# Loading the first feed-forward weights ahead of seven contexts, with the summary weights in another buffer and batch 0's summary row spread by a product

### What does this kernel compute?

```python
# layer 1: one summary row per batch, from the context alone
x1 = kv @ W_in.T + b_in                     # kv: 8 x 361 x 512
states = scan(s = K * s + x1_t)             # K = sigmoid(decay)
summary = mean(states @ W_out.T + b_out)    # over the 361 steps; all linear
x = x + layernorm(layernorm(x) + summary) * gamma + beta
# layer 2: feed-forward with ternary weights and rows rounded to 8 bits
wq = clip(round(w / mean(|w|)), -1, 1)      # one scale for the whole of w1, one for w2
h = gelu(quant(rmsnorm(layernorm(x)) * gamma_f) @ w1q.T)
x = x + quant(h) @ w2q.T
# layer 3: attention with 16 heads over keys and values of the context
k, v = ctx @ wk.T + bk, ctx @ wv.T + bv
# layer 4: eight experts of which each row takes two
```

### Which lines change?

The loads are put in another order: w1's four pieces come right behind wk and wv, ahead of contexts 1 to 7; W_in, W_out, the rows x and the norm vectors follow. W_in and W_out now land in the buffer `ahead`, which held half of w2; so w2's first two pieces take the places of w1's, as those are made ternary, and its last two take W_in's and W_out's places once the products have read them. Batch 0's summary row is spread over 100 partitions by a product into a PSUM bank instead of a trip through DRAM. EARLY goes from 17 to 14: batch 0 has six chunks beside it instead of five, the last batch five instead of three. ScalarE copies the first two batches' values out of PSUM, in place of VectorE; the row statistics of batches 1 to 7 and the cutting of w2's last two pieces move back on VectorE. The cut diff:

```diff
+        winS, woutS = ahead[:, 0], ahead[:, 1]
...
-            if w and c < 2:
-                return ahead[:, c]
-            at = 2 * NT * VW + (c - 2 * w) * WP
+            if w and c > 1:
+                return ahead[:, c - 2]
+            at = 2 * NT * VW + c * WP
...
-        EARLY = 17
+        EARLY = 14
...
-            at = EARLY + 1 + 5 * b
+            at = EARLY + 1 + 5 * b + (b > 0)
             if b == B - 1:
                 return range(at, B * KV), (), (), ()
-            return range(at, at + 2), (at + 2,), (at + 3,), (at + 4,)
+            n = 2 + (b == 0)
+            return range(at, at + n), (at + n,), (at + n + 1,), (at + n + 2,)
...
+            for c in range(NW):
+                sp.dma_start(stage(0, c), w1[c]).then_inc(sem(f"stage_in{c}"), 16)
             for b in range(1, B):
                 sp.dma_start(ctx(b), ctxT[b]).then_inc(sem(f"ctx_in{b}"), 16)
+            sp.dma_start(winS, win).then_inc(sem("win_in"), 16)
+            sp.dma_start(woutS, wout).then_inc(sem("wout_in"), 16)
+            sp.dma_start(boutB, b_out.partition_broadcast(B)).then_inc(sem("wout_in"), 16)
             for rows in S_PARTS:
-                sp.dma_start(XR[rows], x[rows]).then_inc(sem(f"ctx_in{B - 1}"), 16)
-            sp.dma_start(w1s[:], win).then_inc(sem("win_in"), 16)
-            sp.dma_start(w2s[:], wout).then_inc(sem("wout_in"), 16)
-            sp.dma_start(boutB, b_out.partition_broadcast(B)).then_inc(sem("wout_in"), 16)
-            for c in range(NW):
-                sp.dma_start(stage(0, c), w1[c]).then_inc(sem(f"stage_in{c}"), 16)
-            for c in range(2):
-                sp.dma_start(stage(1, c), w2[c]).then_inc(sem(f"ahead_in{c}"), 16)
+                sp.dma_start(XR[rows], x[rows]).then_inc(sem("x_rows_in"), 16)
             for t, src in ((gamma0B, gamma0), (beta0B, beta0), (gammafB, gammaf)):
                 for rows in S_PARTS:
                     sp.dma_start(t[rows, :], src.partition_broadcast(rows.stop - rows.start)).then_inc(sem("vec_in"), 16)
+            for c in range(2):
+                sp.wait_ge(sem("ternary"), c + 1)
+                sp.dma_start(stage(1, c), w2[c]).then_inc(sem(f"stage_in{c}"), 16)
+            for c in range(2):
+                sp.wait_ge(sem("pe_once"), c + 2)
+                sp.dma_start(stage(1, c + 2), w2[c + 2]).then_inc(sem(f"ahead_in{c}"), 16)
             sp.wait_ge(sem("summ_ready"), 1)
             sp.dma_start(summ_dram, summ).then_inc(sem("scratch_out"), 16)
             sp.wait_ge(sem("scratch_out"), 16)
-            sp.dma_start(summB[0:S], summ_dram[0].partition_broadcast(S)).then_inc(sem("summ_in"), 16)
-
-            for c in range(2, NW):
-                sp.wait_ge(sem("ternary"), c - 1)
-                sp.dma_start(stage(1, c), w2[c]).then_inc(sem(f"stage_in{c - 2}"), 16)
 
...
-                sp.wait_ge(sem("summ_used"), after(b))
+                if b > 1:
+                    sp.wait_ge(sem("summ_used"), after(b))
                 sp.dma_start(summB[0:S], summ_dram[b].partition_broadcast(S)).then_inc(sem("summ_in"), 16)
...
             norm_ffn(0)
+            g.wait_ge(sem("mv_all"), B)
+            rsqrt(rs0[0:S, 1:B], mv0[0:S, 1:B, 1], rs0[0:S, 1:B], LN_EPS, "rs_all", 2, B - 1).then_inc(sem("rs_all"), 1)
...
-            for q in range(KC):
-                copy_keys(q)
+            def copy_values(q):
+
+                b, c = divmod(q, KV)
+                c -= KC
+                act.wait_ge(sem("v_mm"), after(b * NT + c + 1))
+                act.copy(vs(b)[0:TC, c * VW:(c + 1) * VW], ps[0:TC, bank_of(q), :]).then_inc(sem("v_copied"), 1)
+
             for c in range(NW):
                 weight_sum(0, c)
-                copy_keys(KV + c)
+                copy_keys(c)
             act.wait_ge(sem("w_scale"), 1)
             for c in range(NW):
                 round_chunk(0, c)
-            for c in range(NT):
-                act.wait_ge(sem("v_mm"), after(NT + c + 1))
-                act.copy(vs(1)[0:TC, c * VW:(c + 1) * VW], ps[0:TC, bank_of(KV + KC + c), :]).then_inc(sem("v_copied"), 1)
-            for c in range(NW):
-                if c:
-                    copy_keys(2 * KV + c - 1)
-                weight_sum(1, c)
+                if c < NT:
+                    copy_values(KC + c)
+            copy_keys(KV)
+            copy_keys(KV + 1)
+            weight_sum(1, 0)
+            copy_keys(KV + 2)
+            weight_sum(1, 1)
+            weight_sum(1, 2)
+            copy_keys(KV + 3)
+            weight_sum(1, 3)
+            copy_values(KV + KC)
+            copy_values(KV + KC + 1)
 
...
+            act.wait_ge(sem("w_scale"), 2)
+            round_chunk(1, 0)
             rows_turned(0)
+            copy_values(KV + KC + 2)
+            round_chunk(1, 1)
             copy_keys(EARLY)
-            act.wait_ge(sem("w_scale"), 2)
-            for c in range(NW):
-                round_chunk(1, c)
             for b in range(B):
...
+                if not b:
+                    for c in range(2, NW):
+                        round_chunk(1, c)
...
-            pe.wait_ge(sem("ctx_in1"), 32)
-            for q in range(KC, KV):
+            pe.wait_ge(sem("ctx_in1"), 16)
+            chunk(KC)
+            weight_total(0)
+            for q in range(KC + 1, KV + 2):
                 chunk(q)
             pe.wait_ge(sem("kvw"), KC * B)
             pe.wait_ge(sem("win_in"), 16)
             for m in range(KC):
                 for k in range(KC):
-                    mm = pe.matmul(ps[:, 7, m * B:(m + 1) * B], w1s[:, k * D + m * P:k * D + (m + 1) * P], kvw[:, k, :],
+                    mm = pe.matmul(ps[:, 7, m * B:(m + 1) * B], winS[:, k * D + m * P:k * D + (m + 1) * P], kvw[:, k, :],
                                    start=(k == 0), stop=(k == KC - 1))
             mm.then_inc(sem("pe_once"), 1)
-            chunk(KV)
+            chunk(KV + 2)
             pe.wait_ge(sem("xm"), 1)
             pe.wait_ge(sem("wout_in"), 32)
             for k in range(KC):
-                mm = pe.matmul(ps[0:B, 6, :], xm[:, k, :], w2s[:, k * D:(k + 1) * D], start=(k == 0), stop=(k == KC - 1))
+                mm = pe.matmul(ps[0:B, 6, :], xm[:, k, :], woutS[:, k * D:(k + 1) * D], start=(k == 0), stop=(k == KC - 1))
             mm.then_inc(sem("pe_once"), 1)
-            for q in range(KV + 1, KV + KC):
+            chunk(KV + 3)
+            pe.wait_ge(sem("summ_ready"), 1)
+            pe.matmul(ps[0:S, 6, :], ident[0:B, 0:1].to_broadcast([B, S]), summ, start=True, stop=True)\
+              .then_inc(sem("pe_once"), 1)
+            for q in range(KV + KC, EARLY - 1):
                 chunk(q)
-            weight_total(0)
-            for q in range(KV + KC, EARLY):
-                chunk(q)
-            pe.wait_ge(sem("summ_ready"), 1)
+            weight_total(1)
+            chunk(EARLY - 1)
 
             def turn_rows_in(b):
                 pe.wait_ge(sem("xqb"), b + 1)
...
                                       identb[0:S, 0:S])
                 mm.then_inc(sem("t1"), 1)
 
-            weight_total(1)
+            pe.wait_ge(sem("summ_used"), after(1))
...
-            for b in range(B):
-                summary_sums(b)
-            row_stats(0, 3)
-            copy_values(KC)
-            row_stats(3, 6)
-            copy_values(KC + 1)
-            row_stats(6, B)
-            copy_values(KC + 2)
 
...
+            summary_sums(0)
+            summary_sums(1)
+            w_scale(0)
+            for b in range(2, B):
+                summary_sums(b)
+            for c in range(3):
+                ternary(0, c)
+            dve.wait_ge(sem("pe_once"), 2)
             dve.tensor_tensor(xm[:], ps[:, 7, 0:KC * B].rearrange("p (k b) -> p k b", k=KC),
                               biases[:, 2, :].unsqueeze(2).to_broadcast([P, KC, B]), ALU.add).then_inc(sem("xm"), 1)
-            dve.wait_ge(sem("pe_once"), 2)
+            dve.wait_ge(sem("x_rows_in"), 32)
+            row_stats(0, 1)
+            ternary(0, 3)
+            dve.wait_ge(sem("pe_once"), 3)
             dve.wait_ge(sem("wout_in"), 32)
             dve.tensor_tensor(summ, ps[0:B, 6, :], boutB, ALU.add).then_inc(sem("summ_ready"), 1)
...
-                dve.wait_ge(sem("summ_in"), 16 * b + 16)
-                dve.scalar_tensor_tensor(out=y[0:S], in0=xr, scalar=rs0[0:S, b:b + 1], in1=summB[0:S],
+                if b:
+                    dve.wait_ge(sem("summ_in"), 16 * b)
+                else:
+                    dve.wait_ge(sem("pe_once"), 4)
+                dve.scalar_tensor_tensor(out=y[0:S], in0=xr, scalar=rs0[0:S, b:b + 1],
+                                         in1=summB[0:S] if b else ps[0:S, 6, :],
                                          op0=ALU.mult, op1=ALU.add).then_inc(sem("summ_used"), 1)
                 dve.wait_ge(sem("summ_used"), after(b + 1))
                 chr_(dve.bn_stats(st6[0:S], y[0:S]), True)
...
+                if not b:
+                    dve.wait_ge(sem("scratch_out"), 16)
```

(45 more changed lines are left out.)

### What did one profiled run look like?

The page is one execution under the profiler, slowest core; times in us unless marked ns, Lnnn a source line. Parts: engine busy times, 40 slices in busy tenths (PEclk is TensorE's granted clock), DMA queues, the critical chain, the costliest instruction groups (busy, mean ns, idle before and its releaser), DMA issues.

```text
span 660.0 us, 10081 instructions
## 1 busy us (share of the span) xinstructions
PE 553.8 (84%) x3342; PEld 341.3 (52%) x3342; DVE 360.5 (55%) x989; ACT 267.8 (41%) x611; POOL 194.6 (29%) x237
## 2 busy tenths in 40 slices
PE   4889695999999999869998998998840699999980
PEld 2454343545555555436766776676630455555540
DVE  4453777667676685267778677777353222222210
ACT  1027771412222232158988677775310122222220
POOL 1010303123123321143446455542705021221220
PEclk9969986999999999979999899896755799999996
DMA  8994770322231200130533123312513245445425
GB/s 324 298 419 119 253 235 0 128 94 70 93 129 51 93 1 0 61 111 13 189 99 111 54 58 111 100 57 83 159 45 103 66 82 96 77 86 97 75 39 131
DMA packets 32663, 72.74 MB, mean 110 GB/s; under 512 B 4042, under 2 KB 19434, under 8 KB 30562
## 3 DMA queue, kind: packets, MB, share of 16 engines
q1 hardware_dynamic: 28198, 63.48, 29.6%
q0 software_dynamic: 4416, 8.63, 8.1%
HBM read 46.40 MB, written 27.33 MB: 112 GB/s over the span
## 4 chain that ended last, share of the span: by engine, by line
PE 59%; DVE 19%; DMA 7%; issue 5%; POOL 4%; ACT 4%; SPq 1%; POOLq 0%; DVEq 0%; ACTq 0%
PE ps L818 9%; PE ps L1123 8%; PE ps L1109 8%; PE ps L812 7%; PE ps L893 4%; DMA w1s<-in_win 4%; PE ps L952 4%; PE ps L876 4%; PE ps L1055 3%; DVE sN L1449 2%; PE ps L944 2%; PE ps L965 2%; ACT hTe L781 1%; POOL g L497 1%; DVE VS L1190 1%
## 5 line engine op out<-in xcount | busy, mean ns | idle before, releaser
L812 PE MATMUL ps<-CT,wkS 128*128 128x364 f32 x224 | 77.8, 501 | 9.3 <-DMA wkS<-in_wk 9.3
L728 ACT ACTIVATE pE<-sN,nmx 100x361 f32<-100x361 f32 x128 | 77.7, 607 | 6.2 <-DVE nmx L1449 6.1
L818 PE MATMUL ps<-wvS,CT 128*121 128x512 f32 x168 | 77.0, 607 | 0.0
L1449 DVE CUSTOM_DVE_ANT_0 sN<-ps,maskS 100x361 f32<-100x361 f32 x128 | 62.0, 531 | 11.3 <-PE ps L944 5.8
L952 PE MATMUL ps<-ident,pE 100*121 100x100 f32 x384 | 63.2, 294 | 1.3 <-ACT pT L719 1.1
L606 POOL DMA_INDIRECT sums_out<-yb,backI x20 | 31.1, 1554 | 109.7 <-ACT yb L791 105.7
L952 PEld LDWEIGHTS ps<-ident,pE 100*121 100x121 f32 x384 | 51.9, 200 | 21.5 <-issue 20.2
L812 PEld LDWEIGHTS ps<-CT,wkS 128*128 128x128 f32 x224 | 44.7, 204 | 35.6 <-issue 14.8
L1123 PE MATMUL ps<-VS,hTe 118*128 x120 | 56.7, 609 | 5.5 <-ACT hTe L781 5.5
L719 ACT COPY pT<-ps 121x300 f32<-121x300 f32 x128 | 51.8, 404 | 22.5 <-PE ps L952 22.3
L1574 DVE TENSOR_TENSOR hb<-ps,b1B 128x352 f32<-128x352 f32 x20 | 10.5, 524 | 88.2 <-PE ps L1109 88.2
(11 more groups left out here) (248 smaller groups left out, 958.5 us busy)
## 6 DMA issues: line engine op xcount, KB each, us to landing
slots_in<-zeros SPq DMA_DIRECT2D x8, 1848.0 KB, 8.9
VS<-in_w SPq DMA_DIRECT2D x6, 1024.0 KB, 30.1
CT<-in_ew SPq DMA_DIRECT2D x8, 704.0 KB
VS<-in_ew SPq DMA_DIRECT2D x8, 672.0 KB
xin<-slots_in SPq DMA_DIRECT2D x20, 264.0 KB, 2.8
CT<-in_ctxT SPq DMA_DIRECT2D x7, 728.0 KB, 11.9
ahead<-in_w SPq DMA_DIRECT2D x2, 1024.0 KB, 34.0
summB<-summary_rows SPq DMA_DIRECT2D x8, 200.0 KB
```

The lines of the kernel that those rows point to most:

```text
L728: act.activation(pE[0:S, q, 0:T], sN[0:S, q, 0:T], ACT.Exp, scale=-1.0, bias=nmx[0:S, h_:h_ + 1], accum_out=sums[0:S, j, h_:h_ + 1]).then_ ...
L812: mm = pe.matmul(ps[:, at, 0:TP], wkS[:, k, m * P:(m + 1) * P], ctx(b)[:, k * TP:(k + 1) * TP], start=(k == 0), stop=(k == KC - 1))
L818: mm = pe.matmul(ps[0:TC, at, :], ctx(b)[:, k * TP + c * TC:k * TP + (c + 1) * TC], wvS[:, k, :], start=(k == 0), stop=(k == KC - 1))
L1449: dve.tensor_tensor_reduce(out=sN[0:S, q, 0:T], in0=ps[0:S, q, 0:T], in1=maskS[0:S, j, 0:T], scale=-1.0, scalar=3.4e38, op0=ALU.add, op1=A ...
```

### How long did it take before?

| what | before |
|---|---|
| median time | 660.88 us |
| profiled execution: its time, its span | 661.93 us, 660.0 us |
| TensorE busy, whole span | 553.8 us (84%) |
| VectorE busy | 360.5 us (55%) |
| ScalarE busy | 267.8 us (41%) |
| share of the chain that ended last: TensorE, VectorE, DMA | 59%, 19%, 7% |
| granted TensorE clock, mean | 0.913 |
| last product of batch 0's feed-forward ends | 116.43 us |
| last row update of the first stage (VectorE, L1283) ends | 276.0 us |

### Did it help?

New time over old: 0.9888, so faster.

The changed kernel takes 655.07 us (median of 20 runs, 649.51 us the fastest) against 661.11 us of the kernel before (20 runs on the same chip). The ratio is 0.9888, with a 95% interval of 0.9863 to 0.9912; on 661.11 us that is 7.4 us (5.8 to 9.1). The medians are of all runs, while the ratio leaves out disturbed ones, among them four of the changed kernel (659.7 to 1393.2 us), without which its median is 653.8 us.

What follows compares the result with a forecast made beforehand. TensorE was taken to bound the first stage, with 23.6 us recoverable (19.3 us of waits, 4.3 us of slow key chunks). Some 7.5 us would stay, so 16 us gained: 645 us, range 637 to 655.

Steps and rivals of the forecast that it cites:

- TensorE sets the stage's end: First stage: TensorE's fixed work hardly waits from about 110 to 270 us, so only 23.6 us lost ahead can return.
- W_in's wait of 5.1 us: TensorE's wait for W_in before its product: mostly goes, since two more chunks stand ahead of that product.
- the first weight's sum: TensorE's wait for w1's sum of absolute values: goes, as w1 is summed during context 0; both sums cost 2.9 us.
- 2 us for w2's sum: TensorE's wait for w2's sum of absolute values: 2 us left after the change, since w2's pieces come last.
- VectorE reaches batch 0's rows some 12 us earlier: Batch 0's row work on VectorE: starts some 12 us earlier, with no transfer and no ternary pieces between.
- the wait of 2.3 us for these rows: TensorE's wait for batch 0's rounded rows before the change: 2.3 us, with nothing left for it in the forecast's remainder.
- Some 6.5 us of waits are left of 19.3: TensorE's first-stage waits: of 19.3 us, 4 to 5 stay for hidden rows and 2 for w2's sums.
- The term for the hidden rows: TensorE's wait for batch 0's hidden rows: 4 to 5 us left of 9.0, behind statistics, batch 1's rows, two w2 pieces.
- About 3.3 of 4.3 us of slow clock come back: Two slow key chunks on TensorE cost 4.3 us extra; about 1 us of slow clock was to stay.
- The strongest way to the other side: w2's held-back loads land late, TensorE stands at w2's total and hidden rows: about 668 us; slower by over 1%: 0.03.

### Why was the prediction right in direction and wrong in size?

The forecast was 645 us, from a gain of 16 us; measured were 7.4 us, and 655.07 us lies just above the range of 637 to 655. The main cause of the measured outcome: TensorE, which sets the end of the first stage, waits for batch 0's row work on VectorE, and the change moves that work forward. TensorE turns batch 0's hidden rows (the Gelu's output, rounded) at 92.0 instead of 106.1 us with two value chunks fewer (6.9 us of work) done, which is 7 us gained. Of the 14.1 us, 11.8 are there when TensorE turns the rows for the first feed-forward product (70.3 against 82.1 us), since w1 is cut by 52.8 us, where before its first piece held the first step until 64.3 us and its other three (7.2 us) stood between the steps; for the other 2.3 us, VectorE cuts two of w2's four pieces (4.9 us) behind the hidden rows instead of ahead of them, and does statistics in their place. The gain is no larger because the row work is held up on its way by a new wait, for the store of the summary rows. With that wait removed alone, by giving the summary rows a buffer of their own, the kernel took 648.09 us, the ratio fell from 0.9888 to 0.9818, and in the traces the first stage ended 5.2 us earlier.

- *TensorE sets the stage's end and only its lost time ahead of 110 us can be given back.* Right. The stage ended 7.9 us earlier, made up of 5.8 us less idle and 2.1 us less busy time of TensorE, and nearly all of it was won by the time batch 0's feed-forward ended (14.3 us earlier, less the two chunks).
- *W_in's wait of 5.1 us and the first weight's sum go.* Right for W_in, for which TensorE did not wait. Waits for absolute sums fell from 2.9 to 0.4 us, but 2.7 of the 2.9 had been for w2's sum, and w1's had cost 0.2. The forecast kept 2 us for w2's sum, which the other waits hid; it came out with 2.1 us when the store's wait was removed.
- *VectorE reaches batch 0's rows some 12 us earlier, with no transfer and no piece of w1 between their steps,* so that the wait of 2.3 us for these rows counts as gone. This is the step that failed. The first step came 9.6 us earlier (54.7 against 64.3 us), and then the third step, which writes over the buffer in which the summary rows lie, waited 5.4 us for their store to DRAM: 16 KB that took 8.4 us behind w2's pieces. So the third step came only 4.2 us earlier, and TensorE still waited 2.6 us for the rows. The diff shows this wait, the forecast passed over it. Removing it moved the stage's end by 5.2 us of the 8.1 us that the stage's gain of 7.9 fell short of the forecast 16. Another wait was new too, 5.1 us for x, which landed only at 49.6 us. With that one removed instead, by loading batch 0's rows first, the kernel took 654.06 us (ratio 0.991): x alone held nothing up, because the store landed no earlier (third step at 61.7 against 61.9 us).
- *Some 6.5 us of waits are left of 19.3, 4 to 5 for the hidden rows and 2 for w2's sums.* The term for the hidden rows had the right size (5.6 us, 5.0 of them in one wait), the sum had not: 13.3 us were left, as 2.2 us for the summary, 2.6 us for batch 0's rows and 2.5 us for a key copy were not in it. These 6.8 us and the 1.2 us of busy time below make up all that was missing. The key copy is no cause of its own: with the key copies put ahead of w2's rounding on ScalarE its wait went, the wait for hidden rows grew by 2.8 us, and the stage ended within 0.3 us of where it had. How much of the 5.0 us is due to the statistics of the other batches, batch 1's rows and two pieces of w2, which VectorE does in front of the hidden rows, was not tried and stays open.
- *About 3.3 of 4.3 us of slow clock come back.* Mis-sized: busy time fell by 2.1 us. The two slow key chunks gave back 2.9 us (5.15 to 2.68 and 4.38 to 3.97 us), and the small products with W_in, which the forecast did not count, 3.3 us (6.97 to 3.65 us). Against that stand 1.1 us for the new product, 1.2 us in the first four key chunks (11.5 to 12.7 us) and slow chunks elsewhere: the granted clock was 0.83 between 50 and 60 us, where two value chunks took 8.8 us instead of 7.0, and 0.67 from 90 to 100 us, after the wait for the hidden rows, where one took 5.3 us instead of 3.5.
- *The strongest way to the other side, w2's late loads, giving 668 us.* It did not come. w2's sum was ready at 63.7 us with 0.4 us of waiting for it. The forecast had no working for the 668.

Which part of the change earned the time: with batch 0's summary row fetched back from DRAM again and all else kept the kernel took 659.92 us, a ratio of 0.9978 (0.9936 to 1.0019) to the kernel before, and its first stage ended 2.7 us earlier than there; with the product alone put into the kernel before it took 661.71 us, 0.9996, and the stage ended within 0.2 us of its old end. Neither half is worth much by itself: in the kernel before VectorE is busy with w1 until it starts batch 0's row at 64.3 us, and in the changed one it stands 11.5 us for the transfer. What the other parts are worth by themselves (14 chunks ahead instead of 17, ScalarE's copies of values, two pieces of w2 cut later) was not tried.

### What carries over to other kernels?

When a change takes a wait off a chain, walk the rest of that chain step by step in the new order, with the landing time of everything each step reads or overwrites; a buffer that still holds data to be stored is such a wait, and a small store issued behind large loads can take far longer than its size tells (8.4 us for 16 KB here). Two changes that free the same chain can be worth little alone and much together (2.7 and 0.1 us of the stage against 7.9 here), so both halves are to be tried together before one is dropped. A wait that disappears on the engine that sets the end counts only if the next one does not grow by as much, as it did here when the wait for a key copy went (2.5 us less, 2.8 us more).

### What did the runs show of the hardware?

While the rows x and the norm vectors landed, the transfers used all DMA engines and moved half of what they moved otherwise: 212 GB/s from 40 to 50 us at a DMA share of 1.01, against 429 GB/s at 1.02 from 10 to 20 us, when weights landed. With x split, the stretch from 45 to 50 us moved 202 GB/s. The kernel before tells that x is enough for it: there x landed between the contexts and W_in, and the norm vectors were issued behind w1 and w2's first pieces, and the stretch from 25 to 30 us moved 218 GB/s at a DMA share of 1.01. What in the shape of this load halves the rate, and whether the norm vectors do it too, no run shows.

The time behind the first stage differs from run to run without any change there, by more than some changes are worth. The kernel before and the same kernel with the product alone ended their first stages within 0.2 us of each other, and their spans were 660.0 and 656.0 us, with TensorE busy for 308.5 and 302.4 us behind it and mean clocks of 0.913 and 0.920. Runs of the changed kernel with a mean clock of 0.925 to 0.932 took 649.5 to 652.0 us, those at 0.914 to 0.920 took 652.0 to 657.8 us. A single profile of each kernel would have shown 11.4 us of gain where the change is worth 7.4 us.
